# GpSimd's sums of the scaled experts, placed later in the next tile and kept in a buffer of their own

**Profiler page.** How to read it: one execution, slowest core, us unless ns; L and a number is a source line. 1 busy time by engine, 2 the same in 40 slices (tenths; PEclk the granted TensorE clock), 3 DMA queues, 4 the chain that set the end, 5 groups by cost and what they waited for, 6 DMA issues and landing times.

```text
span 2480.0 us, 50650 instructions
## 1 busy us (share of the span) xinstructions
PE 2207.0 (89%) x18456; PEld 1587.4 (64%) x18544; DVE 2152.9 (87%) x3182; ACT 1822.3 (73%) x2608; POOL 1074.5 (43%) x1480
## 2 busy tenths in 40 slices
PE   4888888879987899999999999999999999988899
PEld 2444444446555577777777767767767777766687
DVE  6888888769996999999999999999999999987422
ACT  4877777735545688888888888888888888877411
POOL 3312112102223566656656656656656656622200
PEclk9999999979998899999999999999999999999899
DMA  3000000050000699999999999999999999999100
GB/s 128 1 2 2 2 1 1 2 116 1 1 1 1 107 186 188 195 191 189 197 190 191 196 190 190 195 191 190 193 192 195 189 191 193 200 193 191 34 18 17
DMA packets 1119318, 300.69 MB, mean 121 GB/s; under 512 B 1107232, under 2 KB 1116416, under 8 KB 1118208
## 3 DMA queue, kind: packets, MB, share of 16 engines
q1 hardware_dynamic: 1116224, 295.21, 69.1%
q10 hardware_dynamic: 2848, 2.23, 0.3%
HBM read 18.45 MB, written 2.10 MB: 8 GB/s over the span
## 4 chain that ended last, share of the span: by engine, by line
DVE 28%; PE 20%; issue 9%; DMA 5%; ACT 5%; DVEq 0%; SPq 0%; ACTq 0%
DVE parts L1652 13%; DVE lows L1636 12%; DMA partsT<-parts 5%; PE psS L1587 3%; PE psOb L1507 3%; PE psS L1490 2%; PE psS L1492 2%; PE psS L1491 2%; ACT parts L1836 2%; PE psOb L1543 1%; PE psOb L1508 1%; ACT prob L1826 1%; PE psOb L1607 1%; PE psPb L1607 1%; DVE shift L1644 1%
## 5 line engine op out<-in xcount | busy, mean ns | idle before, releaser
L1826 ACT ACTIVATE prob<-psS,shift 128x1024 f32<-128x1024 f32 x512 | 574.1, 1121 | 171.5 <-DVE shift L1644 161.8
L1652 DVE TENSOR_TENSOR parts<-prob,parts 128x1024 f16<-128x1024 f32 x512 | 661.0, 1291 | 23.1 <-ACT parts L1836 19.7
L1636 DVE TENSOR_REDUCE lows<-psS 128x1 f32<-128x1024 f32 x512 | 621.8, 1214 | 4.9 <-PE psS L1492 4.7
L1836 ACT CAST parts<-prob 128x1024 f16<-128x1024 f32 x512 | 536.6, 1048 | 24.3 <-DMA partsT<-parts 20.5
L1490 PE MATMUL psS<-k_hi,q_lo 128*128 128x512 f32 x1024 | 450.4, 440 | 101.2 <-ACT prob L1826 94.2
L1507 PEld LDWEIGHTS psOb<-kv,partsT 128*128 128x128 f16 x4096 | 357.0, 97 | 94.3 <-issue 75.2
L1507 PE MATMUL psOb<-kv,partsT 128*128 128x130 f16 x4096 | 397.3, 221 | 16.2 <-DMA partsT<-parts 16.0
L1491 PE MATMUL psS<-k_lo,q_hi 128*128 128x512 f32 x1024 | 407.2, 398 | 0.0
L1492 PE MATMUL psS<-k_hi,q_hi 128*128 128x512 f32 x1024 | 406.6, 397 | 0.0
L1508 PE MATMUL psOb<-kv,partsT 128*128 128x66 f16 x4096 | 387.2, 193 | 0.0
L1508 PEld LDWEIGHTS psOb<-kv,partsT 128*128 128x128 f16 x4096 | 360.5, 98 | 1.0 <-issue 1.0
(11 more groups left out here) (296 smaller groups left out, 4003.2 us busy)
## 6 DMA issues: line engine op xcount, KB each, us to landing
partsT<-parts SPq DMA_TRANSPOSE x512, 4.8
ef<-in_ewT SPq DMA_DIRECT2D x1, 2048.0 KB, 10.9
rf<-in_rwT SPq DMA_DIRECT2D x1, 2048.0 KB, 10.1
outw_s<-in_outwT SPq DMA_DIRECT2D x1, 2048.0 KB, 8.6
trig<-in_trig SPq DMA_DIRECT2D x2, 1024.0 KB, 11.3
out_x<-ot SPq DMA_DIRECT2D x16, 128.0 KB, 1.7
wug<-in_wupT SPq DMA_DIRECT2D x4, 256.0 KB, 4.0
wug<-in_wgateT SPq DMA_DIRECT2D x4, 256.0 KB, 3.5
```

The source lines that it names most:

```text
L1636: dve.tensor_reduce(lows[:, n % 2, g:g + 1], psS[:, (2 * n + g) % 3, :], AX_X, ALU.min).then_inc(half_min, 1)
L1652: dve.tensor_tensor(parts[:, s, 1, :], prob[:, g, :], parts[:, s, 0, :], ALU.subtract).then_inc(low_done, 1)
L1826: act.activation(prob[:, g, :], psS[:, (2 * n + g) % 3, :], ACT.Exp, bias=shift[:, n % 2:n % 2 + 1], scale=-1.0).then_inc(exp_done, 1)
L1836: act.copy(parts[:, s, 0, :], prob[:, g, :]).then_inc(high_done, 1)
```

**Timings so far.**

| | us |
|---|---|
| time, median of 3 runs (lowest to highest) | 2477.97 (2475.82 to 2478.64) |
| the profiled execution's own time, and its span | 2481.38, 2480.0 |
| first to last start of GpSimd's third addition (L968), 16 tiles | 559.7 to 758.0 |
| start of `combine` in the trace, tiles 0 to 3 | 553.10, 565.77, 578.06, 591.47 |
| the same, three tiles in the middle | 644.48, 657.73, 671.00 |
| GpSimd's additions, shortest and median: first (512 columns, L963) | 1.26, 1.54 |
| second (256 columns, L965) | 0.72, 0.80 |
| third (256 columns, L968) | 0.72, 0.74 |
| one pair operation of VectorE (L839, L840; 512 columns from PSUM), four per tile | 0.68 |
| one combination step (L882; 256 columns from PSUM), four per tile | 0.48 |

**Task.**

```python
logits = (h @ router_w.T + router_b).reshape(T, O, E)
probs = jax.nn.softmax(logits.astype(jnp.float32), axis=-1)
w, sel = jax.lax.top_k(probs, TOP_K)          # TOP_K = 2
w = w / jnp.sum(w, axis=-1, keepdims=True)
c = jnp.zeros((T, E)).at[t_idx, sel].add(w)
expert_out = jnp.einsum('th,eoh->teo', h, expert_w) + expert_b[None, :, :]
final = jnp.einsum('te,teo->to', c, expert_out)
...
x = x + _L0_ffn_ref(_layernorm(x, axis=-1), ...)
```

**Change tried.** GpSimd's three additions per tile become two functions. `add_scaled(t)` makes the first two and waits, beside the scaled experts, for `low_ready` of tile t + 1, VectorE's last step of `best_two` and logarithm there. Its sum goes to the new buffer `total` and no longer into `scaled`, so ScalarE's next tile waits for two additions in place of three. `add_total(t)` adds `total` to `x2` after the first combination step of tile t + 1. A new semaphore counts it. The last tile waits for its own experts and combination alone.

```diff
+        total = sb(L, "total", [P, O])
...
-            dve.wait_ge(added, 3 * NT)
+            dve.wait_ge(totalled, NT)
...
             def scale_experts(t):
                 if t:
-                    act.wait_ge(added, 3 * t)
+                    act.wait_ge(added, 2 * t)
...
         def gpsimd():
+            def add_scaled(t):
+                pool.wait_ge(scaled_ready, 4 * t + 4)
+                if t + 1 < NT:
+                    pool.wait_ge(low_ready, t + 2)
+                pool.tensor_tensor(scaled[:, 0:2, :], scaled[:, 0:2, :], scaled[:, 2:4, :], ALU.add).then_inc(added, 1)
+                pool.wait_ge(added, 2 * t + 1)
+                if t:
+                    pool.wait_ge(totalled, t)
+                pool.tensor_tensor(total[:, :], scaled[:, 0, :], scaled[:, 1, :], ALU.add).then_inc(added, 1)
+                pool.wait_ge(added, 2 * t + 2)
+
+            def add_total(t):
+                pool.wait_ge(combined, 4 * min(t + 1, NT - 1) + (1 if t + 1 < NT else 4))
+                pool.tensor_tensor(x2[:, t, :], x2[:, t, :], total[:, :], ALU.add).then_inc(totalled, 1)
+
             for t in range(NT):
-                pool.wait_ge(scaled_ready, 4 * t + 4)
-                pool.tensor_tensor(scaled[:, 0:2, :], scaled[:, 0:2, :], scaled[:, 2:4, :], ALU.add).then_inc(added, 1)
-                pool.wait_ge(added, 3 * t + 1)
-                pool.tensor_tensor(scaled[:, 0, :], scaled[:, 0, :], scaled[:, 1, :], ALU.add).then_inc(added, 1)
-                pool.wait_ge(added, 3 * t + 2)
-                pool.wait_ge(combined, 4 * t + 4)
-                pool.tensor_tensor(x2[:, t, :], x2[:, t, :], scaled[:, 0, :], ALU.add).then_inc(added, 1)
+                add_scaled(t)
+                add_total(t)
+            pool.wait_ge(totalled, NT)
```

More of the change, by code:

```diff
@@ L759, in mixture @@
         shifted, weighed, expert_ready = sem("m_shifted"), sem("m_weighed"), sem("m_expert_ready")
-        combined, scaled_ready, added = sem("m_combined"), sem("m_scaled"), sem("m_added")
+        combined, scaled_ready, added, totalled = sem("m_combined"), sem("m_scaled"), sem("m_added"), sem("m_totalled")
         def bank(t, j):
```

**Outcome.** New time over old: 0.9947, so faster.

The changed kernel takes 2465.62 us, the median of 4 runs (2461.87 to 2466.81), against 2478.06 us (2475.82 to 2478.64, 4 runs) before on the same chip: 0.9947 of the time, 95% interval 0.9933 to 0.9961, or 12.4 us less. The profiled execution took 2466.08 us, its span is 2464.7 us (2480.0 before).

The account below looks back on a forecast made before the run. VectorE's order was taken to set the 13.26 us pace, with TensorE next at 12.1 to 12.2. Thirteen tiles at 1.05 to 1.2 us plus about 1 us save 14.5 to 16.5 us, giving 2463 us, range 2460 to 2467.

Parts of the forecast that it names:

- the collision: In `behind` and `lse`, two-operand SBUF steps are stretched by GpSimd's additions; removing this saves 0.97 + 0.23 = 1.2 us per steady tile.
- VectorE's operations at the new places: Pair operations and the combination's last three steps read PSUM, so they were expected to keep their length beside GpSimd's additions.
- the strongest counter-argument: Pair operations and combination steps held too, 0.97 us once and 0.23 twice per tile: 2481 us; chance of slower 0.03.
- VectorE's next step on SBUF alone: At the new places, GpSimd's additions were to end some 0.3 us before VectorE's next SBUF-only step.
- TensorE as the next bound: In steady tiles, with VectorE down to 12.06 us, TensorE was to limit the pace to 12.1 to 12.2 us.
- thirteen tiles: Mixture tiles expected to gain 1.05 to 1.2 us each, nearly all on the path.
- two early ones: Early mixture tiles expected to gain less than the others, about 1 us from them together.
- the sum: Over the mixture, gains of thirteen tiles plus the early ones: 14.5 to 16.5 us, nearly all on the path.

**Why the prediction was right.**

The main cause: before the change GpSimd's additions ran beside two VectorE operations that read two SBUF operands, and each of these was held until shortly after the addition was over. The subtraction into `behind` took 1.39 us at the median beside a GpSimd addition and takes 0.42 us now; the addition into `lse` took 0.64 and takes 0.42. VectorE had almost no slack (12.65 us busy in a window of 13), so a tile of the mixture fell from 13.26 to 12.11 us, where TensorE, busy without a gap, is the next bound. The stretch from the first to the last combination fell from 198.44 to 183.66 us, 14.8 us less, and the median of the whole program from 2478.06 to 2465.62 us. In the trace of before, the addition into `lse` ends at 651.18, 0.28 us after GpSimd's third addition at 650.90:

```profile
650.16 0.74 POOL L968 TENSOR_TENSOR x<-x,scaled 128x256 f32<-128x256 f32 x1
...
650.54 0.64 DVE L867 TENSOR_TENSOR lse<-best,log 128x256 f32<-128x256 f32 x1
```

- That the collision was the cost, as the prediction had it, held; the new buffer was not needed. With the additions back at their old places and only the buffer kept, the kernel took 2476.1 us, 0.9994 of before, with both operations as long as before. With the additions at the new places and no buffer it took 2460.3 us at the same pace of 12.11 us.
- That VectorE's operations at the new places, which read PSUM and one SBUF operand, would not be held, held. The four pair operations that begin a tile went from 677 to 688 ns and from 676 to 681 ns at the median; the strongest counter-argument had them and the combination held by 1.43 us a tile. The combination step stayed at 484 ns. With the additions moved on by one step, beside the four operations on SBUF alone that follow (`fours`), two of those grew from 0.68 to 1.78 us and from 0.69 to 1.11 us, the pace was 13.57 us, and the kernel took 2480.8 us: the whole gain was gone. No run here has a VectorE operation with a single operand, from SBUF, beside GpSimd's additions.
- The Trainium skill, "SBUF — State Buffer", section "Who interferes with whom", says the same: a VectorE instruction with two SBUF inputs contends with a GpSimd instruction that reads SBUF, one with at most one SBUF input, outside VectorE's 2-port modes, does not. The runs here agree (1.39 against 0.42 us for `behind`; 0.484 us with and without GpSimd beside the combination step). The Trainium skill, "SBUF — State Buffer", section "SBUF: two separate sides", adds that whichever of the two starts first has the shared ports for the whole instruction, and that the other fully blocks. That fits the runs to about 0.14 us: beside `fours`, GpSimd's first addition, started 0.11 us after a VectorE operation that had 0.58 us still to run, took 1.72 us and not 1.28.
- That GpSimd would be done before VectorE's next step on SBUF alone held: by 0.24 us in the middle tile shown, where about 0.3 was forecast. That margin is all there is.
- TensorE as the next bound, at 12.1 to 12.2 us, held. It is busy for 12.00 of 12 us, its logits end the wait of ScalarE's copy of the odd experts (1.44 us idle before it), and VectorE's third pair operation starts at 645.52, just after that copy ends at 645.49. With all of GpSimd's additions left out the pace was still 12.11 us. VectorE's own length of a tile can be estimated: 13.57 us with the additions beside `fours` less 1.52 us of stretch is 12.05 us, so the two engines are within 0.1 us of each other.
- The size was right in sum: the prediction put thirteen tiles at 1.05 to 1.2 us and two early ones at about 1 us together, 14.5 to 16.5 us, and the two traces show 14.8. The thirteen gave 14.6, of which 0.8 lies in the last tile, whose length hangs on the granted clock (see the last section). The two early ones gave 0.1 and not 1: from 12.67 to 12.72 and from 12.29 to 12.10 us, for `behind` had not been stretched there (0.42 us before the change).
- What the sum did not hold is the scatter of the rest of the program: before the mixture and after it nothing changed, and yet that part differs by up to 5.6 us between profiled executions. So the medians give 12.4 us (by the interval, 9.7 to 16.6), less than the traced loop and less than the 14.5 at which the sum began. That the median fell within the forecast of 2460 to 2467 us is to that extent luck: two kernels of the same pace, with and without the buffer, took 2465.6 and 2460.3 us.

What stays open: why the untouched rest took 2272 to 2274 us in three of the profiled executions and 2268 to 2270 in the other three. Runs of one kernel differ about as much (the changed one took 2461.87 to 2466.81 us), so part of it goes with the run; whether part goes with the kernel is not settled by one traced execution of each.

**What to carry to other kernels.**

Where VectorE sets the pace and GpSimd helps beside it, look in the timeline for VectorE operations of one shape that take very different times, and at what GpSimd runs then. Move GpSimd's work beside VectorE steps that read PSUM and at most one SBUF operand; a place one step further on can lose all of it (a pace of 13.57 against 12.11 us, 2480.8 against 2465.6 us in all). Such a move is worth no more than the distance to the next engine's pace, here 13.26 to 12.11 us with VectorE alone at about 12.05.

**What the runs showed of the hardware.**

- The hold goes both ways. GpSimd's 512-column addition takes 1.26 us alone, 1.53 with `best` and `behind` beside it and 1.72 beside `fours`; its 256-column addition 0.72 alone and 1.06 beside `fours`. The two together stretched VectorE by 1.52 us beside `fours` and, with the third, by 1.2 us at the old places.
- An operation that was held ends 0.12 to 0.14 us earlier than its full length after the other's end: `behind`, 0.42 us alone, ended 0.29 us after the addition before the change, `lse` 0.28; the first held operation of `fours`, 0.68 us alone, 0.56 us after (646.94 against 646.38).
- The order of the starts decides who is held. In an early tile of the kernel before, `behind` started 0.15 us ahead of GpSimd's addition: it kept 0.42 us, and the addition took 1.43 us in place of 1.26.

```profile
569.38 0.42 DVE L857 TENSOR_TENSOR behind<-second,best 128x256 f32<-128x256 f32 x1
...
569.53 1.43 POOL L963 TENSOR_TENSOR scaled<-scaled 128x512 f32<-128x512 f32 x1 [9.13 <-ACT scaled L941]
```

- At the end of the mixture TensorE first waits for VectorE (2.42 us idle in the changed kernel), and then its granted clock falls from the full 2.4 GHz to 1.2: from 728.0 to 734.7 us in the changed kernel, where the last tile (from the last combination but one to the last) took 13.48 us, and from 729.2 to 732.6 in the kernel without the buffer, where it took 12.24, with the same instructions on TensorE. With the additions beside `fours` the clock was low from 746.8 to 753.5, as long as in the changed kernel, yet the tile took 12.28 us: TensorE was busy for only 0.29 of the first 2.4 us of that, against 1.99 in the changed kernel. That fits a clock that costs time only while TensorE has work; no run tests it by itself.
